# Mixer turn with grouped sums of squares and output banks of their own; second head with gates per block and weights between the gathers

### What is the reference?

```python
x = x + 0.5 * _L0_ffn_ref(_layernorm(x), gate_w, expert_w, expert_b)
x = x + _L0_attn_ref(_layernorm(x), W_in, b_in, conv_w, ..., norm_w, W_out, b_out, mup_vector)
x = x + 0.5 * _L0_ffn_ref(_layernorm(x), gate_w, expert_w, expert_b)

# the mixer, from its causal convolution on
xBC = silu(conv(xBC) + conv_b)
dt = softplus(dt + dt_bias); a = exp(dt * -exp(A_log))
states = scan over time of (a * state + dt * x * B)
y = einsum(states, C) + D_param * x
y = y * silu(z)
yg = y.reshape(..., G, D_SSM // G)
var = mean(yg * yg, axis=-1)              # a mean square for each token and group
y = (yg * rsqrt(var + EPS)) * norm_w
return y @ W_out + b_out

# the mixture
logits = einsum('td,ed->te', xf, gate_w)  # then the top 2, and a softmax over them
y = einsum('td,edo->eto', xf, expert_w) + expert_b
out = einsum('te,eto->to', gates, y)
```

### What does the change do?

In the mixer, GpSimd's `add_squares` is gone. `sum_squares` multiplies 32 columns of ones with both halves of the squares, chunk c into rows 32c to 32c+31 of bank 5; ScalarE keeps that (`keep_sums`), TensorE turns it (`turn_sums`), and `mean_square` reads one column of each 32. Output tile 0 goes to bank 6 in place of bank 7. VectorE does `scan_decay` 2 and `decay_b` 0 of the next block after `split_y_lo` in place of before `finish_y`, and `mean_square` before `weigh` 0 and `scan_decay` 3. GpSimd's `decay_c` waits for the block's states.

In the second head a gate is computed for four tiles at a time: the gate weights, padded to 32 columns, are held, and the turned tokens (512 columns) stream; the four parts lie in four row groups of a bank, which ScalarE copies out, TensorE turns and VectorE adds up in `choose`. Experts 2 to 5 are fetched after the gathers 2, 4, 6 and 8 in place of before the first gather, and 6 and 7 no longer wait for the stored rows. `fetch_expert` issues two transfers of 1 MB each. Left out below: allocations, semaphores, the filling of `gw_wide`.

```diff
 STATE_END = 4416
+FETCH_AFTER = {2: 2, 4: 3, 6: 4, 8: 5}
...
                                              bass.IndirectOffsetOnAxis(m.table[:, n:n + 1], 0)).then_inc(m.xg_in[n % U], 16)
+                if m is mixes[1] and n in FETCH_AFTER:
+                    fetch_expert(pool, m, FETCH_AFTER[n])
                 if n == U:
...
             tok = slice(first, end)
-            dve.wait_ge(nm.xt_used, nm.at(NT // PAIR, end // PAIR))
-            st.then(nc.vector.tensor_copy(m.logits[:, tok, :].rearrange("p t e -> p (t e)"), bank[:, 0:n * NE]))
+            if m is mixes[0]:
+                dve.wait_ge(nm.xt_used, nm.at(NT // PAIR, end // PAIR))
+                st.then(nc.vector.tensor_copy(m.logits[:, tok, :].rearrange("p t e -> p (t e)"), bank[:, 0:n * NE]))
+            else:
+                dve.wait_ge(nm.turned, turned_by("logits", first // QT))
+                st.then(nc.vector.tensor_reduce(m.logits[:, tok, :], bank[:].rearrange("p (t k c) -> p t c k", t=n, k=KD)[:, :, 0:NE, :], AX_X, ALU.add))
             for t in range(first, end):
...
-        half_banks, out_banks_of = (banks[2], banks[3]), (banks[7], banks[0], banks[1], banks[7])
+        half_banks, out_banks_of = (banks[2], banks[3]), (banks[6], banks[0], banks[1], banks[7])
...
                 pe.wait_ge(v_ready, b.count(1))
+                pe.wait_ge(out_added, b.plus(-1).count(QT, 1))
             for c in range(QT):
...
-            pe.wait_ge(sq_added, b.count(1, 1))
-            for i in range(QT):
-                last = nc.tensor.matmul(banks[5][:, i:i + 1], z_c[:, b.par, 0, i * P:(i + 1) * P], ones[:, 0:1], start=True, stop=True)
-            last.then_inc(sq_done, 1)
+            pe.wait_ge(sq_ready, b.count(1, 1))
+            for j in range(CT):
+                for c in range(QT):
+                    last = nc.tensor.matmul(banks[5][c * NS:(c + 1) * NS, 0:P], ones[:, 0:NS], z_c[:, b.par, j, c * P:(c + 1) * P],
+                                            start=(j == 0), stop=(j == CT - 1), skip_group_check=True)
+            last.then_inc(sq_summed, 1)
+        def turn_sums(pe, b):
+            pe.wait_ge(sums_kept, b.count(1, 1))
+            nc.tensor.transpose(banks[5][:, P:2 * P], z_c[:, b.par, 0, 0:P], ident[:]).then_inc(sq_done, 1)
...
                 pe.wait_ge(y_split, b.count(1, 1))
-                if not b.first:
-                    pe.wait_ge(out_added, b.count(QT))
-            elif i == QT - 1:
-                pe.wait_ge(out_added, b.count(QT, 1))
-            elif not b.last:
+            elif b.last:
+                if i > 1:
+                    pe.wait_ge(out_added, b.count(QT, i - 2))
+            elif i < QT - 1:
                 pe.wait_ge(in_taken, b.plus(1).count(IN_TILES, ZA + i))
+            elif not b.first:
+                pe.wait_ge(out_added, b.count(QT))
             for j in range(CT):
...
                 turn_x(pe, nx)
+            turn_sums(pe, b)
             for i in range(QT):
...
             nc.scalar.activation(z_c[:, b.par, :, :], x_c[:, b.par, :, :], ACT.Square).then_inc(sq_ready, 1)
+        def keep_sums(act, b):
+            act.wait_ge(sq_summed, b.count(1, 1))
+            act.sem_inc(waited, 1)
+            nc.scalar.copy(z_c[:, b.par, 0, 0:P], banks[5][:, 0:P]).then_inc(sums_kept, 1)
...
                 split_w_hi(act, next_weights(b), XB)
+            keep_sums(act, b)
             if not b.last:
...
             dve.sem_inc(waited, 1)
-            nc.vector.tensor_scalar(v_grp[:], banks[5][:, 0:QT], 1.0 / GC, EPS, ALU.mult, ALU.add).then_inc(v_ready, 1)
+            nc.vector.tensor_scalar(v_grp[:], banks[5][:, P:2 * P].rearrange("p (c r) -> p c r", c=QT)[:, :, 0], 1.0 / GC, EPS, ALU.mult, ALU.add).then_inc(v_ready, 1)
...
                 scan_decay(dve, nx, 1)
-                scan_decay(dve, nx, 2)
-                decay_b(dve, nx, 0)
             finish_y(dve, b)
...
             if not b.last:
+                decay_b(dve, nx, 0)
+                scan_decay(dve, nx, 2)
+            mean_square(dve, b)
+            if not b.last:
+                weigh(dve, nx, 0)
                 scan_decay(dve, nx, 3)
-                weigh(dve, nx, 0)
-            mean_square(dve, b)
             if weights_change(b, NQ - 2):
...
-        def add_squares(pool, b):
-            assert CT == 2
-            pool.wait_ge(sq_ready, b.count(1, 1))
-            pool.sem_inc(waited, 1)
-            nc.gpsimd.tensor_tensor(z_c[:, b.par, 0, :], z_c[:, b.par, 0, :], z_c[:, b.par, 1, :], ALU.add).then_inc(sq_added, 1)
         def root(pool, b):
...
             if not b.last:
+                pool.wait_ge(state_ready, b.count(QT - 1, QT - 1))
                 decay_c(pool, b.plus(1))
-            add_squares(pool, b)
             root(pool, b)
...
         end = At(NG - 1, NQ - 1)
-        end_banks = (banks[7], banks[6], banks[4], banks[7])
+        end_banks = (banks[6], banks[4], banks[7], banks[6])
+        head_banks = (banks[0], banks[1], banks[5], banks[7])
+        HEAD_ORDER = []
+        for t in range(NT):
+            HEAD_ORDER.append(("turn", t))
+            if t > QT and t % QT == 1:
+                HEAD_ORDER.append(("gate", t // QT - 1))
+            if t > QT and t % QT == QT - 1:
+                HEAD_ORDER.append(("logits", t // QT - 1))
+        HEAD_ORDER += [("gate", NQ - 1), ("logits", NQ - 1)]
+        def turned_by(what, n):
+            at = HEAD_ORDER.index((what, n))
+            return mx.norm.at(NT, sum(w != "gate" for w, _ in HEAD_ORDER[:at + 1]))
+        def kept_by(what, n):
+            at = HEAD_ORDER.index((what, n))
+            return mx.norm.at(NT, sum(w != "logits" for w, _ in HEAD_ORDER[:at + 1]))
...
             if t >= 2:
-                pe.wait_ge(nm.xt_ready, nm.at(NT, t - 1))
+                pe.wait_ge(nm.xt_ready, kept_by("turn", t - 2))
             for k in range(KD):
...
-        def head_gate(pe, t):
+        def head_gate(pe, q):
             nm = mx.norm
-            pe.wait_ge(nm.xt_ready, nm.at(NT, t + 1))
-            if t == 0:
-                pe.wait_ge(out_added, end.count(QT))
-            col = t % HEAD * NE
+            pe.wait_ge(nm.xt_ready, kept_by("turn", q * QT + QT - 1))
+            if q == 0:
+                pe.wait_ge(gate_ready, 2)
+            pe.wait_ge(out_added, (BLOCKS - 1) * QT if q < 2 else BLOCKS * QT)
+            if q == 2:
+                pe.wait_ge(v_ready, BLOCKS)
             for k in range(KD):
-                last = nc.tensor.matmul(banks[t // HEAD][:, col:col + NE], mx.xt[:, t % 2, k, :], gw_T[:, k, :],
-                                        start=(k == 0), stop=(k == KD - 1))
+                last = nc.tensor.matmul(head_banks[q][k * NS:(k + 1) * NS, :], mx.gw_wide[:, k, :], mx.xt[:, q % 2, k, :],
+                                        start=True, stop=True, skip_group_check=True)
             last.then_inc(nm.xt_used, 1)
+        def head_logits(pe, q):
+            nm = mx.norm
+            pe.wait_ge(nm.xt_ready, kept_by("gate", q))
+            for i in range(QT):
+                last = nc.tensor.transpose(head_banks[q][:, i * P:(i + 1) * P], mx.part[:, q % 2, i * P:(i + 1) * P], ident[:])
+            last.then_inc(nm.turned, 1)
...
             sum_squares(pe, end)
-            for i in range(1, QT):
+            out_tile(pe, end, 1)
+            turn_sums(pe, end)
+            for i in range(2, QT):
                 out_tile(pe, end, i)
-            for t in range(HEAD):
-                head_gate(pe, t)
-                if t + 2 < HEAD:
-                    head_turn(pe, t + 2)
-            for t in range(HEAD, NT + 2):
-                if t < NT:
-                    head_turn(pe, t)
-                if t >= HEAD + 2:
-                    head_gate(pe, t - 2)
+            for what, n in HEAD_ORDER[2:]:
+                if what == "turn":
+                    head_turn(pe, n)
+                elif what == "gate":
+                    head_gate(pe, n)
+                else:
+                    head_logits(pe, n)
             expert_tensor(pe, mx)
...
         def head_keep(act, t):
-            nm = mx.norm
-            act.wait_ge(nm.turned, nm.at(NT, t + 1))
+            nm, q = mx.norm, t // QT
+            act.wait_ge(nm.turned, turned_by("turn", t))
             if t == 0:
                 act.wait_ge(wo_split, NG)
-            if t >= 2:
-                act.wait_ge(nm.xt_used, nm.at(NT // PAIR, t - 1))
-            nc.scalar.copy(mx.xt[:, t % 2, :, :], banks[2 + t % 2][:].rearrange("p (k t) -> p k t", k=KD)).then_inc(nm.xt_ready, 1)
+            if q >= 2:
+                act.wait_ge(nm.xt_used, nm.at(NT // PAIR, q - 1))
+            nc.scalar.copy(mx.xt[:, q % 2, :, t % QT * P:(t % QT + 1) * P], banks[2 + t % 2][:].rearrange("p (k t) -> p k t", k=KD)
+                           ).then_inc(nm.xt_ready, 1)
+        def head_part(act, q):
+            nm = mx.norm
+            act.wait_ge(nm.xt_used, nm.at(NT // PAIR, q + 1))
+            if q >= 2:
```

(43 more changed lines are left out.)

### What does the profiler show before the change?

One profiled execution on the slowest core, in us unless ns is written; L12 is line 12 of the kernel. 1 busy time (PEld: TensorE's weight loads), 2 busy tenths in 40 slices (PEclk: granted clock), 3 DMA queues, 4 the chain that ended last, 5 costly groups with the idle time before them and its releaser, 6 DMA issues.

```text
span 1398.3 us, 26066 instructions
## 1 busy us (share of the span) xinstructions
PE 1168.8 (84%) x7619; PEld 961.4 (69%) x7620; DVE 1029.1 (74%) x1608; ACT 539.4 (39%) x1212; POOL 330.0 (24%) x316
## 2 busy tenths in 40 slices
PE   5758994089678999999999999999999998489980
PEld 5646783067457778777777777777777778468870
DVE  6652433997678898989899889989898995523336
ACT  2501110056745454545545454545454444111110
POOL 1034562160001111111111111111111121246640
PEclk9999997589889999999999999999999997589995
DMA  9469545415483242532533433425234314944439
GB/s 358 186 249 411 174 164 200 133 32 173 144 213 106 77 117 77 126 82 71 122 105 70 108 104 81 104 77 131 79 77 114 100 61 181 413 146 164 165 128 360
DMA packets 111937, 209.17 MB, mean 150 GB/s; under 512 B 13710, under 2 KB 40954, under 8 KB 107542
## 3 DMA queue, kind: packets, MB, share of 16 engines
q1 hardware_dynamic: 96832, 150.86, 35.9%
q0 software_dynamic: 14784, 57.68, 11.7%
q10 hardware_dynamic: 278, 0.10, 0.0%
HBM read 145.67 MB, written 62.91 MB: 149 GB/s over the span
## 4 chain that ended last, share of the span: by engine, by line
PE 38%; DVE 26%; issue 9%; DMA 3%; ACT 2%; DVEq 1%; POOL 1%; SPq 1%; ACTq 0%; POOLq 0%
PE bank L1181 10%; DVE x_c L1377 10%; PE bank L538 8%; PE bank L1096 5%; PE bank L1122 3%; DVE x_c L1460 3%; PE bank L1108 2%; PE bank L1059 2%; PE bank L1152 2%; DVE xres L775 2%; DVE wts L1399 1%; PE bank L1622 1%; PE bank L527 1%; DVE wts L1422 1%; DVE xres L1451 1%
## 5 line engine op out<-in xcount | busy, mean ns | idle before, releaser
L1096 PE MATMUL bank<-xn_hi,w_hi 128*128 128x512 f32 x512 | 207.7, 406 | 12.8 <-DVE w_lo L1359 12.8
L1096 PE MATMUL bank<-xn_lo,w_hi 128*128 128x512 f32 x512 | 200.9, 392 | 0.0
L1096 PE MATMUL bank<-xn_hi,w_lo 128*128 128x512 f32 x512 | 200.9, 392 | 0.0
L753 DVE TENSOR_TENSOR mix_y_sb<-bank,mix_eb 128x512 f32<-128x512 f32 x78 | 53.9, 692 | 170.9 <-issue 99.1
L1181 PE MATMUL bank<-wo_hi,y_both 128*128 128x512 f32 x512 | 176.7, 417 | 1.4 <-DVE y_both L1373 1.4
L1377 DVE SCALAR_TENSOR_TENSOR x_c<-x_raw,par,x_c 128x512 f32<-128x512 f32 x192 | 167.9, 888 | 10.6
L1399 DVE TENSOR_TENSOR_SCAN wts<-a_flat,ident 128x512 f32<-128x512 f32 x128 | 152.4, 1211 | 3.8 <-DMA a_flat<-a_rows 3.8
L589 ACT CAST mix_xg_T_hi<-bank 128x512 fp32r<-128x512 f32 x78 | 45.8, 587 | 264.6 <-PE bank L527 264.6
L1515 POOL TENSOR_TENSOR z_c<-z_c 128x512 f32<-128x512 f32 x32 | 48.7, 1521 | 419.7 <-ACT z_c L1319 419.7
L1096 PEld LDWEIGHTS bank<-xn_hi,w_hi 128*128 128x128 f32 x512 | 96.9, 189 | 38.1 <-DVE w_lo L1359 13.3
L1451 DVE SCALAR_TENSOR_TENSOR xres<-bank,rs_grp,xres 128x512 f32<-128x512 f32 x128 | 90.9, 745 | 41.5 <-PE bank L1181 20.8
(11 more groups left out here) (259 smaller groups left out, 2282.3 us busy)
## 6 DMA issues: line engine op xcount, KB each, us to landing
a_flat<-a_rows SPq DMA_DIRECT2D x128, 256.0 KB, 3.7
w_raw<-in_L_attn_W_in_dram SPq DMA_DIRECT2D x36, 256.0 KB, 3.5
mix_w_raw<-in_L_ffn_expert_w_dram SPq DMA_DIRECT2D x8, 1024.0 KB, 11.7
xn_rows<-mix_xn SPq DMA_DIRECT2D x8, 1024.0 KB, 6.7
w_parts_hi<-mix_w_hi SPq DMA_DIRECT2D x8, 1024.0 KB, 19.4
w_parts_lo<-mix_w_lo SPq DMA_DIRECT2D x8, 1024.0 KB, 21.8
mix_w_raw<-pair_rows SPq DMA_DIRECT2D x8, 1024.0 KB, 13.0
g_rows<-g_stage SPq DMA_DIRECT2D x16, 512.0 KB, 3.0
```

Source lines behind the costliest of these rows:

```text
L753: nc.vector.tensor_tensor(m.y_sb[:, u, :], out_banks[u][:], m.eb[:, ds(e * (D // UNIT), D)], ALU.add).then_inc(m.y_ready, 1)
L1096: last = nc.tensor.matmul(banks[i % 2][:], w_grp[pw][:, i, k, :], xn[px][:, k, b.tb * BLK:(b.tb + 1) * BLK], start=(k == 0 and n == 0), st ...
```

### How long did it take before?

| what | value |
|---|---|
| median of 3 runs | 1406.9 us (1404.66 to 1408.49) |
| the profiled execution's own time, and its span | 1400.0 us, 1398.3 us |
| busy: TensorE, VectorE, ScalarE, GpSimd | 84%, 74%, 39%, 24% of the span |
| 560 to 1080 us (mixer) | 3583 matrix instructions; at 168 in a block that is 21.3 blocks of 24.4 us |
| one block, from inside_chunks at 1105.1 to the next at 1127.6, and from there to 1150.0 | 22.5 and 22.4 us, TensorE busy 22.38 and 22.15 |
| TensorE's granted clock, 560 to 1080; 1170 to 1200; 1200 to 1230 | 0.98; 0.64; 0.50 |
| transfers while weights are fetched (around 1190 to 1215) | 414 to 428 GB/s |
| a gather in 1150 to 1300, median from issue to landing | 3.4 us |
| gathers of the experts' steady part, from start to start (1240.42, 1243.61, 1246.83) | 3.2 us |

### What happened to the run time?

The kernel now needs 4.2% less time.

| what | before | after |
|---|---|---|
| median | 1405.8 us (1398.2 to 1408.5, 4 runs) | 1343.5 us (1342.7 to 1345.2, 4 runs) |
| ratio, 95% interval | | 0.9577 (0.9547 to 0.9607) |
| profiled execution: its time, its span | 1400.0, 1398.3 us | 1342.7, 1340.7 us |
| first block's inside_chunks to the last block's, over 31 | 746.4 us, 24.08 us a block | 701.6 us, 22.63 us a block |
| span's start to TensorE's end with the mixer | 1170.0 us | 1126.6 us |

The quotient of the two medians, 0.9557, lies inside the ratio's interval. Of the 57.6 us that the two profiled spans differ by (the medians differ by 62.3 us), 43.3 us come from the mixer, 11.3 us from the second head up to the first gather and 3.0 us from the experts.

The account below looks back on a forecast made before the run. The mixer's path was taken to alternate between TensorE and VectorE. Terms of 33 (mixer), 5 (second head) and 8 us (first gather) gave 46 us off 1406.9, less a little for unseen waits: 1363 us, between 1346 and 1386.

Parts of the forecast that it names:

- GpSimd's addition no longer runs beside VectorE's convolution: Mixer: taking the addition of squares off GpSimd frees about 0.9 us of VectorE time per block.
- The wait of TensorE for the sum: Mixer: TensorE sums both halves of the squares itself, so its wait for GpSimd goes; no separate size given.
- The mixer's term: Mixer: 1.1 us taken back in each of 30 blocks, 33 us in all.
- the 1.1 us taken back in a block: Mixer: gain per block, set against 22.4 us without waits and some 24.4 us on average.
- The way in which the prediction could have failed: Mixer: sum, copy, turn and mean square reach VectorE late, stalling both engines 1.6 us in 31 blocks; near 1412 us.
- The head's term: Second head: four one-tile gates per block become one wide product and one turn; 5 us off.
- ScalarE sets the pace: Second head: with the wide gate product, ScalarE's copies limit the gain, taken as 5 us.
- The gather's term: Experts: first gather, 11.35 us behind four experts' weights, lands sooner with those weights between the gathers; 8 us off.
- the later weights arrive before their tiles: Experts: 2 MB of weights pass in about 5 us at 420 GB/s, and a tile takes 3.2 us.

### Why was the prediction right in direction and too small?

The time was forecast at 1363 us, between 1346 and 1386; it came to 1343.5 us, ratio 0.9577 (0.9547 to 0.9607). Faster was right. The median lies 2.5 us below the range (by the ratio, from the 1406.9 us that the forecast started at, it would be 1347.4 us, at the range's lower end), because two terms of the sum were too small and one was too large.

**The main cause: GpSimd's addition no longer runs beside VectorE's convolution.** This step was right, and its size too: it was put at 0.9 us of VectorE time a block, and the six convolution instructions fell from 892 to 750 ns each, 0.85 us a block. With the addition back on GpSimd the kernel took 1371.3 us, 28 us more; with an addition of other tiles at that place, whose result nobody needs, it took 1366.8 us, and a block 23.56 us in place of 22.63. In both the convolution's instructions rose from 750 to about 900 ns. The wait of TensorE for the sum, which the prediction counted as well, is not what counted: with the addition back it was 1.8 us in 21 blocks. The Trainium skill, in "SBUF — State Buffer", section "Who interferes with whom", states that a VectorE instruction with two SBUF inputs contends with a GpSimd instruction that reads SBUF; by that rule the convolution, which reads two SBUF tiles, is held up, and the trace agrees (5.57 us against 4.56 for six).

**The mixer's term was 33 us and measured 43.** The step that failed is the 1.1 us taken back in a block: it was 24.08 - 22.63 = 1.45 us. The forecast counted VectorE's work and the waits there, and put TensorE's clock in the mixer at nothing. (It also set the block at 24.4 us on the mean, from a count of instructions, and at 22.4 us without waits; from start to start the mean was 24.08 us, and a block without waits now takes 22.1 us.) Of the 1.45 us, 0.58 us are idle time of TensorE and 0.86 us are busy time. Before, its granted clock fell from 2.4 to 1.2 GHz 12 times between the first block and the last, for 44.4 us in all; after, it never did (with the same mixer, in the kernel that fetches the weights ahead of the gathers, twice, both in the first block, for 6.6 us). Ten of these falls began within 1 us of the end of a wait of 1.0 us for the activated x (not every such wait brought one), and the other two lie in the first block. A block with one fall took 25.4 us where one with the same waits took 24.0 us without; the 44.4 us are 13 times the length of that fall, so they cost some 18 us, an estimate. So a part of what the addition cost came by way of the clock, behind the waits that it made. Besides, TensorE's own products for the norm take 0.68 us on the chain in place of 1.05. And 5.6 us of the gain lie in the first block alone, which took 26.0 us in place of 31.5.

By differences of the blocks' means: the kernel with all of the change but VectorE's new order and the decay product's wait has 23.11 us a block, so the sums on TensorE, with the output bank, are worth 0.97 us (30 us over 31 blocks), and the clock falls there only in the first block, for 10.0 us in all. The new order on top, without the decay's wait, gives 22.53, so 0.58 us (18 us): VectorE's wait for the root falls from 21.6 to 0.9 us in about 21 blocks, TensorE's wait for the activated x from 15.2 to 5.7. The wait itself costs 0.10 us a block (3 us), less than the intervals tell apart. The output bank alone wasn't tried, and no run changes the clock by itself.

**What the prediction did not see: the decay product moved too.** GpSimd's product of the decays now waits for the block's states, and the sum has no term for it. With VectorE's old order and that wait the kernel took 1378.5 us; with the old order and the product at its old place 1355.6 us. So with the old order 23 us hang on where one instruction of 1.3 us runs: beside the scans (mean 1350 ns against 1212) or beside the additions of the output. With the new order, taking the wait out made no difference that the intervals show (1339.2 us).

**The way in which the prediction could have failed did not come.** It was that sum, copy, turn and mean square reach VectorE late. In the changed kernel TensorE waits 1.2 us in all over 21 blocks for the copy, and VectorE 0.1 us ahead of the mean square.

**The head's term was 5 us and measured 11.3.** ScalarE sets the pace, as forecast: it is busy for 14.24 of 16.4 us. The step that failed is the size: the 5 us was taken without a sum, and TensorE's part shrank by more. Its clock, 0.64 on the mean from 1170 to 1200 us before, was granted in full from 1126.6 to 1143 us, and the gates' products with their turns took 6.8 us in place of 22.1. A tile's gate took 0.79 us before the clock fell at 1178.6 us and 1.51 us behind that. At 0.79 us the 16 gates would have taken 12.6 us, so of the 15.3 us some 9.5 us are the clock's and 5.8 us the wide products', an estimate. No run put the old head back, so which part of the 11.3 us each made is not shown.

**The gather's term was 8 us and measured 3.0.** The first gather did fall from 11.35 to 3.43 us, 7.9 us less, as forecast. The failed step is "the later weights arrive before their tiles", taken as if nothing else stood behind them. They do arrive, and TensorE's waits show none for weights; but the stores of results go through the same queue of GpSimd, and from the first gather's landing to the end the kernel took 176.1 us in place of 171.1. A store that was issued behind 2 MB of weights took 8.6 us on the chain, and VectorE needs its buffer back. With the weights of four experts put back ahead of the gathers these 5 us came back: 171.0 us. The Trainium skill, in "DMA: Bandwidth & Descriptors", section "Two DMAs through the same engine are not ordered", states that within one queue of one DMA engine the descriptors start in order; the trace agrees, with 3.43 us for a gather ahead of the weights and 19.9 us for one behind those of four experts. That kernel took 1351.4 us, as its first gather landed so late; its fetches began only 5.6 us ahead of the gather, so fetches that start earlier, and wait for nothing, were not tried.

### What carries over to other kernels?

Before an instruction is given to GpSimd because it has time, look at what VectorE runs beside it: here 1.3 to 1.7 us on an engine a quarter busy cost 0.93 us of every block, through VectorE's work that TensorE waits for. Take such an instruction away, or put it beside VectorE's work on PSUM; and when an order is changed, look again at all that now lies beside it. Look at the granted clock behind every wait of TensorE, as a short wait can cost more than its own length. A large fetch put between small transfers of the same queue delays the transfer behind it, be it a gather or a store, so look for every one whose landing somebody waits for.

### What did the runs show of the hardware?

- The slowing goes both ways. In the changed kernel GpSimd's root, of 128x4 elements, takes 2.2 us on the mean where it starts beside the weighing, against 1.09 us before, and the decay product 1.75 against 1.29 us.
- Most of the time that two such instructions run beside each other is lost: a scan of 1.22 us took 2.30 beside a product that ran with it for 1.22 us, and six convolution instructions took 1.01 us longer beside an addition of 1.32 us. VectorE's addition of the output, which reads a PSUM bank and one SBUF tile, kept its 0.75 us beside the same product.
- The lower clock was granted to a busy TensorE too: in the head before, TensorE was busy for 29.89 of 30 us, with turns and with gates of eight columns, and its clock fell at 1178.6 us all the same.
- Four products of 32 columns side by side are cheap: the sums over both halves, 8 products with 128 columns streaming, take 0.57 us on the chain in a block, where 4 products of one column took 1.05 us with the loads of the squares as weights.
